# Selection matmuls replaced by a gather and an add on GpSimd for 47 of 64 batches

## The diff under test

In the branch without routing, batches 17 to 63 no longer use the one-hot matrix, nor the high and low parts of the pool. ScalarE multiplies the pool by the gate while it copies it out of PSUM; SyncE stores this table (77 rows of 2 KB) in DRAM; GpSimd gathers one row of it for every row of the batch by four indirect DMAs, and adds the gathered rows to x1 in SBUF tile by tile. SyncE stores x1 when GpSimd has added, no longer when VectorE has. The bias is now part of every pooled row. The row numbers are made once, at batch 0, by two small matmuls. Batches 0 to 16 still use the one-hot way. `turns` calls `quiet_batch` for each of batches 16 to 63, unrolled.

```diff
-        decay[PATCHES, PATCHES] = 1.0
+        decay[PATCHES, :] = 1.0
...
+        FIRST_GATHERED = GROUP * ROUTED + 1
...
             def all_full():
-                for g in range(ROUTED, LAST):
-                    turn(g, False, False)
-                turn(LAST, False, True)
+                for b in range(GROUP * ROUTED, BATCH):
+                    quiet_batch(b, b % GROUP)
...
 # SyncE
+                def store_gated(b):
+                    eng.wait_ge(gated_ready, b - FIRST_GATHERED + 1)
+                    eng.dma_start(pool_dram[b % GROUP], gated_pool[b % 2]).then_inc(gated_stored[b % 2], DMA)
+
+                def gathered_batch(b, k):
+                    row_tiles = x1_dram[b].rearrange("(t p) d -> p t d", p=P)
+                    if b + 1 < BATCH:
+                        store_gated(b + 1)
+                    eng.wait_ge(x1_ready, TPB * (b + 1))
+                    if b + GROUP < BATCH:
+                        load(b + GROUP, k)
+                    if b >= FIRST_GATHERED:
+                        eng.wait_ge(summed, TPB * (b - FIRST_GATHERED + 1))
...
+                        eng.dma_start(row_tiles[:, own], x1[k][:, own]).then_inc(x1_stored[k], DMA)
...
 # GpSimd
+                def gather_pool(b, k):
+                    hold(eng, gated_stored[b % 2], stored_of(b), passed)
+                    if b >= FIRST_GATHERED + GROUP:
+                        hold(eng, summed, TPB * (b - GROUP - FIRST_GATHERED + 1), passed)
+                    for t in range(TPB):
+                        column = t // 2 * BATCH + b
+                        eng.indirect_dma_start(
+                            rows[k][:, t, 0:D], None, pool_dram[k], bass.IndirectOffsetOnAxis(plug_rows[:, t % 2, column:column + 1], 0),
+                            bounds_check=PATCHES - 1, oob_is_err=False).then_inc(gathered[k], DMA)
+
+                def add_gathered(b, k):
+                    eng.wait_ge(gathered[k], gathered_of(b))
+                    for t in range(TPB):
+                        eng.wait_ge(x1_ready, TPB * b + t + 1)
+                        eng.tensor_tensor(x1[k][:, t, :], x1[k][:, t, :], rows[k][:, t, 0:D], ALU.add).then_inc(summed, 1)
+
+                def quiet_batch(b, k):
...
+                    if b + 1 < BATCH:
+                        lo_patch(b + 1, (k + 1) % GROUP)
+                    if b + 2 < BATCH:
+                        root(b + 2, (k + 2) % GROUP)
+                    if b >= FIRST_GATHERED:
+                        gather_pool(b, k)
+                        add_gathered(b, k)
...
 # TensorE
+                def quiet_batch(b, k):
+                    for t in range(TPB):
+                        n = TPB * b + t
+                        end = b == BATCH - 1
+                        if not (end and t == TPB - 1):
+                            turn_tile(n + 1, (t + 1) % 2)
+                        if t == TPB - 1 and not end:
+                            depool(b + 1, k + 1, quiet=True)
+                        if b < FIRST_GATHERED:
+                            mix_tile(n, b, k, t, lambda: None)
+                        else:
+                            project(n, t, lambda: None, last=True)
...
 # ScalarE
+                def gate_pool(row):
+                    eng.wait_ge(pooled, row + 1)
+                    if row >= FIRST_GATHERED + 2:
+                        eng.wait_ge(gated_stored[row % 2], stored_of(row - 2))
+                    eng.activation(gated_pool[row % 2], ps_d[0:PATCHES, :], ACT.Copy, scale=gate[0:PATCHES, :]).then_inc(gated_ready, 1)
...
 # VectorE
+                def quiet_batch(b, k):
+                    nk, ak = (k + 1) % GROUP, (k + 2) % GROUP
+                    end = b == BATCH - 1
+                    for t in range(TPB):
+                        n = TPB * b + t
+                        if not (end and t == TPB - 1):
+                            lo_tile(n + 1, (t + 1) % 2)
+                        if b + 2 < BATCH:
+                            stats(b + 2, (b + 2) // GROUP + 1, ak, (t,))
+                        if t == 0 and not end:
+                            shifts(b + 1, nk)
+                            patches(b + 1, nk)
+                            if b + 1 < FIRST_GATHERED:
+                                onehots(b + 1, (b + 1) // GROUP + 1, nk)
+                        if t == TPB - 1:
+                            if b + 2 < BATCH:
+                                spreads(b + 2, ak)
+                            if b + 1 < FIRST_GATHERED:
+                                lo_pool(b + 1, nk)
+                        add_tile(n, b // GROUP, k, t)
```

More of the change, by code:

```diff
@@ L63, in constants @@
 def constants():
-    decay = np.zeros((ROWS, ROWS))
+    decay = np.zeros((ROWS, PATCHES))
     q, p = np.meshgrid(np.arange(PATCHES), np.arange(PATCHES))
     decay[:PATCHES, :PATCHES] = np.where(q >= p, np.exp(_LOGP) * np.exp(-_DT * np.maximum(q - p, 0)), 0.0)
-    decay[PATCHES, PATCHES] = 1.0
+    decay[PATCHES, :] = 1.0
     at = np.arange(P)
@@ L123, in mix @@
         eye = shared.eye
-        decay = sb("decay", [ROWS, ROWS])
-        decay_hi = sb("decay_hi", [ROWS, ROWS], F32R)
-        decay_lo = sb("decay_lo", [ROWS, ROWS], F32R)
+        decay = sb("decay", [ROWS, PATCHES])
+        decay_hi = sb("decay_hi", [ROWS, PATCHES], F32R)
+        decay_lo = sb("decay_lo", [ROWS, PATCHES], F32R)
         lens_i = sb("lens_i", [P, PATCHES], I32)
@@ L133, in mix @@
         pos = sb("pos", [P, SEQ // 2], F16)
-        is_end = [sb(f"is_end{i}", [P, SEQ // 2], F16) for i in range(MARKS)]
+        early = sb("early", [P, MARKS * SEQ // 4])
+        is_end = [early[:, i * SEQ // 4:(i + 1) * SEQ // 4].bitcast(F16) for i in range(MARKS)]
         eye16 = sb("eye16", [P, P], F16)
@@ L164, in mix @@
         patch_lo = [sb(f"patch_lo{i}", [ROWS, D], F32R) for i in range(2)]
-        pool_hi = [sb(f"pool_hi{i}", [ROWS, D], F32R) for i in range(2)]
-        pool_lo = [sb(f"pool_lo{i}", [ROWS, D], F32R) for i in range(2)]
-        onehot = [sb(f"onehot{i}", [ROWS, SEQ], F32R) for i in range(2)]
+        pool_hi = [sb(f"pool_hi{i}", [PATCHES, D], F32R) for i in range(2)]
+        pool_lo = [sb(f"pool_lo{i}", [PATCHES, D], F32R) for i in range(2)]
+        onehot = [sb(f"onehot{i}", [PATCHES, SEQ], F32R) for i in range(2)]
+        gated_pool = [early[0:PATCHES, i * D:(i + 1) * D] for i in range(2)]
+        plug_rows = sb("plug_rows", [P, 2, 2 * BATCH], I32)
         xn = [sb(f"xn{i}", [P, D]) for i in range(2)]
@@ L218, in mix @@
         ps_m, ps_c = ps_r, ps_p
+        ps_turned = ps_r
         marks_loaded = sem("marks_loaded")
@@ L259, in mix @@
         onehot_ready = sem("onehot_ready")
+        plug_turned = sem("plug_turned")
+        plug_rows_ready = sem("plug_rows_ready")
+        gated_ready = sem("gated_ready")
+        gated_stored = [sem(f"gated_stored{i}") for i in range(2)]
+        gathered = [sem(f"gathered{i}") for i in range(GROUP)]
+        summed = sem("summed")
         passed = sem("passed_mix")
@@ L285, in mix @@
         plug_dram = nc.dram_tensor("plug_dram", [BATCH, SEQ], F16, kind="Internal").ap()
+        pool_dram = [nc.dram_tensor(f"pool_dram{i}", [PATCHES, D], F32, kind="Internal").ap() for i in range(GROUP)]
         LOADS = [
@@ L298, in mix @@
         ROUTED = 4
+        FIRST_GATHERED = GROUP * ROUTED + 1
+        FLAGS = 1
         ENTRIES = TOP_K * TPB * DMA
@@ L304, in there, with stored_of, gathered_of, turns @@
             return not isinstance(row, int) or 0 <= row < BATCH
+        def stored_of(b):
+            return DMA * ((b - FIRST_GATHERED) // 2 + 1)
+        def gathered_of(b):
+            return TPB * DMA * ((b - FIRST_GATHERED) // GROUP + 1)
         def judged(g):
             return not isinstance(g, int) or g >= ROUTED - 1
-        def turns(eng, turn, after, rest=None):
+        def turns(eng, turn, quiet_batch, after, rest=None):
             for g in range(ROUTED):
@@ L371, in _, with store_halves @@
                     load_plug(k, k)
+                def store_halves(b, k, row_tiles):
+                    eng.wait_ge(x1_ready, TPB * (b + 1) - 1)
+                    eng.dma_start(row_tiles[:, 0:TPB - 1], x1[k][:, 0:TPB - 1]).then_inc(x1_stored[k], DMA)
+                    eng.wait_ge(x1_ready, TPB * (b + 1))
+                    eng.dma_start(row_tiles[:, TPB - 1:], x1[k][:, TPB - 1:]).then_inc(x1_stored[k], DMA)
                 def turn(g, last=False):
@@ L377, in turn @@
                         if last and k == GROUP - 1:
[L378 to L381, removed]
+                            store_halves(b, k, row_tiles)
                             continue
@@ L387, in turn, with load_first_quarter @@
                             load_plug(b + GROUP, k)
-                turn(0)
-                with eng.Fori(1, LAST) as g:
-                    turn(g)
-                eng.wait_ge(w_lo_ready, KC)
-                load_quarter(eng, io, shared.weights[:].rearrange("p (m c h) -> p m c h", m=2, c=KC), 0, 0, shared.first_loaded)
```

(103 more changed lines are left out.)

## The program it belongs to

```python
# x = x + tanh(g_xattn) * xattn(layernorm(x), ctx, lens)
h = rmsnorm(embeds, g_res)
h = jnp.einsum('bld,ed->ble', h, W_in) + b_in
h_patch = rmsnorm(patch_embeds, g_init)[..., :512]
...
# decayed running sum over the 77 patches -> depool (bsz, 77, 512)
plug = jnp.clip(jnp.cumsum(boundary_mask, axis=1) - 1, 0, plen - 1)
depool_out = depool[jnp.arange(bsz)[:, None], plug]
return depool_out + h
# x = x + tanh(g_ffn) * ffn(layernorm(x)): router, top 2 of 8,
# each expert takes its first 1024 tokens in order
```

## The kernel as it stood

| | |
|---|---|
| Median of 3 runs | 2195.02 us (2193.82 to 2197.72) |
| Profiled execution, its own time | 2194.82 us |
| Its span | 2193.0 us |
| TensorE matmul busy | 2153.1 us, 98%, x10461 |
| VectorE busy | 1175.6 us, 54% |
| ScalarE busy | 834.7 us, 38% |
| GpSimd busy | 419.6 us, 19% |
| Granted TensorE clock, mean | 0.994 |

### One profiled run, no edit

The page is one execution under the profiler, slowest core; times in us unless marked ns, Lnnn a source line. Parts: engine busy times, 40 slices in busy tenths (PEclk is TensorE's granted clock), DMA queues, the critical chain, the costliest instruction groups (busy, mean ns, idle before and its releaser), DMA issues. The chain is left out here.

```text
span 2193.0 us, 30597 instructions
## 1 busy us (share of the span) xinstructions
PE 2153.1 (98%) x10461; PEld 1781.6 (81%) x10461; DVE 1175.6 (54%) x2592; ACT 834.7 (38%) x1353; POOL 419.6 (19%) x391
## 2 busy tenths in 40 slices
PE   5999999999999999999989999999999999999998
PEld 4888888888888888888868888888888888888887
DVE  7788787666666766666544243333424334243331
ACT  3565665444444544444333132231313213132230
POOL 2155555111111111111100201102011020210202
PEclk8999999999999999999999999999999999999999
DMA  4466643454545445454351332214222242332301
GB/s 141 137 221 211 230 149 115 165 169 151 181 146 175 156 164 170 149 182 147 114 174 58 130 97 92 91 60 140 77 96 86 72 129 77 99 107 62 121 24 58
DMA packets 161889, 280.90 MB, mean 128 GB/s; under 512 B 23439, under 2 KB 61647, under 8 KB 161775
## 3 DMA queue, kind: packets, MB, share of 16 engines
q1 hardware_dynamic: 140164, 227.09, 32.1%
q0 software_dynamic: 18560, 50.63, 6.6%
q10 hardware_dynamic: 3051, 1.73, 0.3%
HBM read 178.39 MB, written 111.64 MB: 132 GB/s over the span
## 5 line engine op out<-in xcount | busy, mean ns | idle before, releaser
L503 PE MATMUL ps_o<-w_hi,xt_hi 128*128 128x512 f32 x1024 | 424.4, 414 | 0.0
L505 PE MATMUL ps_o<-w_hi,xt_lo 128*128 128x512 f32 x1024 | 403.2, 394 | 0.0
L504 PE MATMUL ps_o<-w_lo,xt_hi 128*128 128x512 f32 x1024 | 400.1, 391 | 0.0
L620 ACT ACTIVATE xt_hi<-ps_t 128x512 fp32r<-128x512 f32 x256 | 152.8, 597 | 451.6 <-PE ps_t L480 451.6
L756 DVE SCALAR_TENSOR_TENSOR x<-ps_o,gate,x_in 128x512 f32<-128x512 f32 x256 | 191.9, 750 | 199.0 <-PE ps_o L523 199.0
L1283 DVE TENSOR_TENSOR prod<-ps_a,silu 128x512 f32<-128x512 f32 x128 | 88.5, 691 | 301.9 <-PE ps_a L1134 280.0
L1091 POOL DMA_INDIRECT out_x<-new,this_ids x64 | 68.3, 1067 | 873.2 <-DVE new L1294 873.2
L505 PEld LDWEIGHTS ps_o<-w_hi,xt_lo 128*128 128x128 f32 x1024 | 192.6, 188 | 44.3
L1225 ACT ACTIVATE h_hi<-prod 128x512 fp32r<-128x512 f32 x128 | 80.9, 632 | 371.0 <-DVE prod L1283 371.0
L504 PEld LDWEIGHTS ps_o<-w_lo,xt_hi 128*128 128x128 f32 x1024 | 194.3, 190 | 34.0
L503 PEld LDWEIGHTS ps_o<-w_hi,xt_hi 128*128 128x128 f32 x1024 | 193.3, 189 | 34.7
(11 more groups left out here) (132 smaller groups left out, 3452.5 us busy)
## 6 DMA issues: line engine op xcount, KB each, us to landing
x_in<-in_x SPq DMA_DIRECT2D x64, 1024.0 KB
out_x<-x SPq DMA_DIRECT2D x63, 1024.0 KB, 5.2
c_in<-in_ctx SPq DMA_DIRECT2D x64, 308.0 KB
tok<-tokens_dram SPq DMA_DIRECT2D x64, 256.0 KB, 2.8
o_raw<-in_W_out SPq DMA_DIRECT2D x64, 256.0 KB, 4.5
weights<-in_W SPq DMA_DIRECT2D x16, 512.0 KB, 3.7
weights<-in_V SPq DMA_DIRECT2D x16, 512.0 KB, 5.4
wv_raw<-in_W SPq DMA_DIRECT2D x16, 512.0 KB, 4.0
```

Of the source, the lines that this page charges most:

```text
L503: eng.matmul(ps_o[j][:], xt_hi[j][:, own], w_hi[:, c, :], start=c == 0, stop=False)
L504: eng.matmul(ps_o[j][:], xt_hi[j][:, own], w_lo[:, c, :], start=False, stop=False)
L505: eng.matmul(ps_o[j][:], xt_lo[j][:, own], w_hi[:, c, :], start=False, stop=False)
L620: eng.activation(xt_hi[j][:], ps_t[j][:], ACT.Copy).then_inc(hi_ready, 1)
```

## A guess before measuring

TensorE bounds the quiet batches before; after, GpSimd's in-order chain was expected to set the period. 46 periods longer by some 1.3 us (+60), some 8 us behind the last batch, less a little: +63, 2258 us, range 2205 to 2325.

## Timing with the edit

Run time went up by 7.9%.

The changed kernel takes 2368.63 us (median, 2366.7 to 2372.78) against 2194.44 us before, measured beside it: a ratio of 1.079, 95% interval 1.0777 to 1.0803, or +174.2 us. The forecast was +63 us and at most 2325 us.

What follows compares the result with a forecast made beforehand.

Steps and rivals of the forecast that it cites:

- TensorE bounds the quiet batches: Before the change TensorE is always busy, 15.3 us a batch; without the selection matmuls it needs 13.5, giving back 86 us.
- GpSimd's chain would take this back and more: GpSimd's in-order queue from root to low patch takes 16 to 17.4 us, against 2.5 before, outweighing TensorE's 86 us.
- The terms of the chain: On GpSimd: root 1.17 us, gathers 7.8 until the last lands, four adds 5.2 to 6.6, low patch 1.29, semaphores 0.5.
- issues and adds: On GpSimd: three gather issues at 1.05 us plus 0.4 of gap each, and four adds at 1.3 to 1.64 us.
- the landing: The last gather of a batch lands 3.5 us later; more DMA traffic beside the gathers can only lengthen this.
- The period as half the sum of chain and 16.9 us: Quiet batches: with GpSimd's chain up to some 17 us, the period is about half of chain plus 16.9, 16.5 to 17.1.
- A slip in the sum: Total over the quiet batches: 46 periods longer by some 1.3 us, +60 us; with the end counted, +63 us.
- The tail: Behind the last batch GpSimd still gathers and adds, holding up the expert stage by some 8 us.
- The strongest way to the other side: Landings of 2 us and adds under 1.2 make GpSimd's chain 12 us, period 14.5, time 2165 us; faster had chance 0.14.

## Review

### Why the prediction was wrong: the mechanism right, two terms mis-sized

The main cause of the +174 us: on GpSimd, whose queue is in order, the change puts four gathers, the wait for them and four adds between the root (a small step on VectorE's spreads, for a batch two ahead) and the low patch (the low part of that batch's patch, for which TensorE's pool matmuls wait). This chain takes 17.8 us on average, 18.2 us in the pair of batches read, where TensorE's own work is 13.5 us a batch. With the same instructions, only the adds (and the store behind them) moved one batch back in the queue, the kernel took 2155.1 us in place of 2368.6, and 1.9% less than before the change.

- **That TensorE bounds the quiet batches, and would need 13.5 us without the selection matmuls: right.** With the adds moved back and then left out the period was 13.49 us. Before the change it was 15.34.
- **That GpSimd's chain would take this back and more: right**, by the reordered run. Filling TensorE with 644 idle matmuls, some 147 us of work, cost 16 us: it was not the bound any more.
- **The terms of the chain: issues and adds about right, the landing too short.** Four gathers were issued in 5.2 us (forecast 4 x 1.05 and three gaps of 0.4, 5.4), the adds took 1.27 us each (forecast 1.3 to 1.64). Landing was taken from gathers of the expert stage, 3.5 us from issue, which leaves 2.5 us of waiting behind the last issue; measured were 5.1 us on average. The prediction said that traffic can only lengthen it and gave that no number. Some of it is the load of x, issued in the same microseconds: with that load cut to one row the wait was 3.7 us and the time 2307.0 us. Shorter adds made up for a part: the chain comes to 17.8 us on average where the middle of the forecast was 16.7.
- **The period as half the sum of chain and 16.9 us: the form was right, and the 16.9 too small.** The form says that of two batches one takes the chain of GpSimd, the other the way from a pool set through 13.5 us of TensorE's work and 3.4 us more to VectorE's next spreads. This way was priced at full clock. In the pair read, a stall of 7.7 us was followed by 6 us at the 1.2 GHz level, TensorE took 16.0 us from one batch's pool matmuls to the transposes ahead of the next, not 13.1, and the way came to 19.5 us. The prediction let TensorE stall and did not ask what the clock would do.
- **What the two terms are worth.** By GpSimd's rows the chain was 1.1 us a batch longer than forecast, 52 us over 46 periods, and GpSimd waited 1.03 us a batch for the spreads, where the forecast's own terms leave 0.1: 43 us. With the 60 us forecast these are 155 us, where 157 were measured. The clock can have cost at most the 45 us that GpSimd waited in all for spreads behind its first gather, as long as the chain keeps its length: a root that comes earlier only fills that wait. This is worked out from rows, not isolated: the run made for it (matmuls in the place of the stall) only moved the stall into another batch. In the reordered kernel the clock of these batches was 1.00, and in the run whose adds don't wait the period was 14.7 us where the clock stayed at 1.00 and 18.1 us where it fell and VectorE's steps were held by the adds.
- **A slip in the sum.** The middle of the forecast chain gives a period of 16.8 us, 1.5 us longer than before and 67 us over 46 periods; the sum used 1.3 and 60.
- **The tail: too small.** 8 us were forecast behind the last batch, about 15 measured: gathers and adds of batch 63 end 10.5 us behind the start of TensorE's last matmul, and the expert stage starts 7 us after that, where before it started 2.1 us behind that start.
- **The strongest way to the other side, landings of 2 us and adds under 1.2 us:** neither came. The median landing was 4.0 us or more from issue in every run, an add 1.27 us.
- **A term that was not in the sum:** two small steps of VectorE, for spreads and shift, wait for GpSimd's adds. In the changed kernel the adds run in the stall or mostly beside steps that are not held, so it cost little: the step for the spreads took 0.38 us on average (600 to 1000 us) in place of 0.17. In the reordered kernel it took 2.77 us, and the adds are the 0.8 us a batch between 14.28 and 13.49 us, 40 us of time.

### What to carry to other kernels

Before moving work to an engine with slack, add up the in-order chain between what it waits for and what others wait for from it, waits for its own DMAs included; its busy share (19% before, 36% after) says nothing of that. Where a DMA has to be waited for in such a queue, put the use one round later: here the same instructions then took 213 us less. And where a forecast makes TensorE stall for some microseconds again and again, price the stretch behind each stall at the lower clock too, but only as far as another engine waits for it: here the pair read lost 2.9 us on TensorE, and of that no more than GpSimd's wait for the spreads, 2.1 us a pair on average, can have come through.

### What the runs showed of the hardware

- Beside GpSimd's adds (128x512, two SBUF inputs), two VectorE steps of 128x4 with all operands in SBUF were held: that for the spreads (a tensor and a constant) took 2.77 us on average in place of 0.17, and that for the shift (two tensors) up to 4.66 us in place of 0.15. They were held not to the end of one add, but until the last of three or four back-to-back adds had ended. The subtraction that reads PSUM (0.69 us), the statistics on 128x512 (0.68 us) and their aggregation (0.16 us), which read one tensor in SBUF, kept their times beside such adds (835.4 to 840.4 us of the changed kernel; the aggregation at 821.6 us of the reordered one). The Trainium skill, "SBUF — State Buffer", section "SBUF: two separate sides", says that GpSimd and VectorE share a port pair, for VectorE's operations in a 2-port mode or with two SBUF inputs, and that whichever starts first keeps it for its whole instruction while the other blocks; the trace agrees on who waits, and shows that here VectorE's step was still held when the next add began.
- Each of the 21 stalls of TensorE of 5.4 us or more in the changed kernel was followed by matmuls 0.43 us apart (1.2 GHz) for 3.5 to 6.8 us. Shorter ones went either way: one of 3.52 us was followed by the lower level and one of 3.36 us by a granted clock of 1.00 over the next 5.7 us; in the run without the wait for gathers stalls of 2.1 us were followed, or not, by some 3 us at the lower level (0.57 granted from 616 to 620 us, 1.00 from 820 to 822 us). The Trainium skill, "TensorE: Matmul & The Clock Gate", section "HAM oscillation — how this bites in real kernels", describes a matmul loop that waits for a DMA in every round and starts each round at the lower clock; the trace agrees for the long stalls.
- Gathers of 128 rows of 2 KB took a median of 4.6 us from issue to landing with the kernel's loads beside them and 4.0 us with the load of x cut; where GpSimd's adds didn't wait for them or were left out it was 5.0 to 6.0 us, except 4.6 us in the reordered kernel. Issuing one held GpSimd for 1.02 us and 0.30 us more to the next.
